# Destination indices turned to rows before their store, in a three-layer graph network with a segment maximum

### What is the reference?

```python
# x: 100000 x 256 f32; src, dst: 25000 edges; 3 layers
for l in range(3):
    xi = x[src]
    xj = x[dst]
    e = relu((xj - xi) @ thetas[l].T + xi @ phis[l].T)
    agg = segment_max(e, src, num_segments=N)
    agg = where(agg < -1e+30, 0.0, agg)
    mu, var = agg.mean(axis=0), agg.var(axis=0)
    x = relu((agg - mu) * rsqrt(var + 1e-5) * gammas[l] + betas[l])
return layernorm(x_in + x)
```

### Which lines change?

The four columns per tile of a group are no longer stored as they stand. When four groups (16 tiles) have been picked, TensorE transposes their 16 columns of `half_dst` into a corner of `row_ps`, ScalarE copies the 16 rows of 128 values to a new buffer `dst_t`, and one store per four groups writes 16 pieces of 512 bytes. Whatever writes to `row_ps` next waits for that copy, and the loads of `dst_row` wait for the store of their batch. The broadcast of the places goes to 128 partitions; the one-hot still uses 125. In layer 1 ScalarE copies the rows of group g - 3 out of `row_ps` between the gathered and the own columns of group g, where it did so behind all columns and the signs. Some semaphores of the preparation are merged into one that counts.

```diff
-        place_b = sb("place_b", [EPP, BROAD, GE], f16, layering)
+        place_b = sb("place_b", [P, BROAD, GE], f16, layering)
+        dst_t = sb("dst_t", [4 * G, 2, P], f32, layering)
...
+        BATCH = 4
+
+        def batch_ended_by(g):
+            return g // BATCH if 0 <= g < NG and (g % BATCH == BATCH - 1 or g == NG - 1) else None
+
+        def tiles_of(batch):
+            return slice(BATCH * G * batch, min(BATCH * G * (batch + 1), NT))
...
-        def dst_out_of(g):
-            return dst_out[g % 2], 16 * (g // 2 + 1)
+        def dst_out_of(batch):
+            return dst_out[batch % 2], 16 * (batch // 2 + 1)
...
-                    sp.dma_start(place_b[:, g % BROAD, :], place_row[g * GE:(g + 1) * GE].partition_broadcast(EPP)).then_inc(place_in[g % BROAD], 16)
-
-                def store_dst(g):
-                    sp.wait_ge(dst_ready, g + 1)
-                    if g >= 2:
-                        sp.wait_ge(*dst_out_of(g - 2))
-                    with nc.allow_non_contiguous_dma(reason="a column of each tile"):
-                        sp.dma_start(dst_row[g * GE:(g + 1) * GE].rearrange("(j p) -> p j", p=P), half_dst[:, G * g:G * g + G]).then_inc(dst_out[g % 2], 16)
+                    sp.dma_start(place_b[:, g % BROAD, :], place_row[g * GE:(g + 1) * GE].partition_broadcast(P)).then_inc(place_in[g % BROAD], 16)
+
+                def store_dst(batch):
+                    sp.wait_ge(dst_kept, batch + 1)
+                    tiles = tiles_of(batch)
+                    sp.dma_start(dst_row[tiles.start * P:tiles.stop * P].rearrange("(t p) -> t p", p=P),
+                                 dst_t[0:tiles.stop - tiles.start, batch % 2, :]).then_inc(dst_out[batch % 2], 16)
 
                 def load_dst(g):
-                    sp.wait_ge(*dst_out_of(g))
+                    sp.wait_ge(*dst_out_of(g // BATCH))
...
-                    for g in range(AHEAD_DST - 1):
-                        store_dst(g)
...
-                            if g + AHEAD_DST - 1 < NG:
-                                store_dst(g + AHEAD_DST - 1)
+                            if batch_ended_by(g + AHEAD_DST - 1) is not None:
+                                store_dst(batch_ended_by(g + AHEAD_DST - 1))
...
+                    def keep_dst(batch):
+                        tiles = tiles_of(batch)
+                        act.wait_ge(dst_turned, batch + 1)
+                        if batch >= 2:
+                            act.wait_ge(*dst_out_of(batch - 2))
+                        nc.scalar.copy(dst_t[0:tiles.stop - tiles.start, batch % 2, :], row_ps[0:tiles.stop - tiles.start, 3, 0:P]).then_inc(dst_kept, 1)
...
+                        if more and g >= 3:
+
+                            keep_rows(g - 3)
                         act.wait_ge(*i_in_of(layer, g))
...
                     if one:
+                        keep_dst(0)
                         gathered_columns(0)
...
+                            if batch_ended_by(g + AHEAD_DST) is not None:
+                                keep_dst(batch_ended_by(g + AHEAD_DST))
                             if g + 2 < NG:
                                 gathered_columns(g + 2)
...
-                            if more and g:
+                            if more and g + 2 >= NG:
                                 keep_rows(g - 1)
...
+                def turn_dst(batch):
+                    tiles = tiles_of(batch)
+                    pe.wait_ge(dst_picked, min(NG, BATCH * (batch + 1)))
+                    nc.tensor.transpose(row_ps[0:tiles.stop - tiles.start, 3, 0:P], half_dst[:, tiles], ident[:]).then_inc(dst_turned, 1)
...
                             pe.wait_ge(dst_picked, min(NG, g + 2 + AHEAD_DST))
+                            pe.wait_ge(dst_kept, min(NG - 1, g + 1 + AHEAD_DST) // BATCH + (1 if batch_ended_by(min(NG - 1, g + 1 + AHEAD_DST)) is not None else 0))
...
+                        turn_dst(0)
                         turn_j(0)
...
-                                pe.wait_ge(dst_picked, g + AHEAD_DST)
-                                if g >= 2:
+                                if g < 2:
+                                    pe.wait_ge(dst_picked, g + AHEAD_DST)
+                                    pe.wait_ge(dst_kept, 1)
+                                else:
                                     pe.wait_ge(row_ready[0], g - 1)
                                 look_up_dst(g + AHEAD_DST)
...
+                            if batch_ended_by(g + AHEAD_DST) is not None:
+                                turn_dst(batch_ended_by(g + AHEAD_DST))
...
-                    nc.vector.tensor_scalar(hot[:, g % 2, :], place_b[:, g % BROAD, :], kcol[0:EPP, 0:1], None, ALU.is_equal).then_inc(hot_ready, 1)
+                    nc.vector.tensor_scalar(hot[:, g % 2, :], place_b[0:EPP, g % BROAD, :], kcol[0:EPP, 0:1], None, ALU.is_equal).then_inc(hot_ready, 1)
```

More of the change, by code:

```diff
@@ L213, in gnn_program @@
             "s_const", "s_pool", "s_dve", "s_sort", "word_turned", "s_raw", "s_out", "edge_ready", "edge_turned")
[L214 to L219, removed]
+        (place_ready, place_out, pens_ready, pens_out, tiles_ready, tiles_turned, src_cols, table_ready) = sems(
+            "place_ready", "place_out", "pens_ready", "pens_out", "tiles_ready", "tiles_turned", "src_cols", "table_ready")
+        SOURCES, LOWS, PUTS_TO, ENDS = 1, 2, 3, 4
+        (hot_ready, dst_found, dst_picked, dst_ready, dst_turned, dst_kept, side_ready, pos_found, pos_picked, pos_ready) = sems(
+            "hot_ready", "dst_found", "dst_picked", "dst_ready", "dst_turned", "dst_kept", "side_ready", "pos_found", "pos_picked", "pos_ready")
         w_in, w_t, w_ev, pen_clear, var_ready, sd_ready, bn_ready = sems("w_in", "w_t", "w_ev", "pen_clear", "var_ready", "sd_ready", "bn_ready")
@@ L630, in turn @@
                         ins.then_inc(signal_, 1)
-                    pe.wait_ge(src_ready, 1)
-                    turn(0, src_turned)
+                    pe.wait_ge(tiles_ready, SOURCES)
+                    turn(0, tiles_turned)
                     nc.tensor.matmul(edge_ps[:, 0:1], down[:], here[:, WC:WC + 1], start=True, stop=True)
                     nc.tensor.matmul(edge_ps[:, 1:2], up[:], here[:, 1:2], start=True, stop=True).then_inc(edge_turned, 1)
-                    pe.wait_ge(lo_ready, 1)
-                    turn(1, lo_turned)
+                    pe.wait_ge(tiles_ready, LOWS)
+                    turn(1, tiles_turned)
                 def look_up_dst(g):
@@ L750, in layer_ @@
                             if g == 0:
-                                pe.wait_ge(put_ready, 1)
+                                pe.wait_ge(tiles_ready, PUTS_TO)
                                 for h in range(2):
                                     ins = nc.tensor.transpose(tp[2][:, h * TC:(h + 1) * TC], cols[0:TC, 2, h * P:(h + 1) * P], ident[0:TC, 0:TC])
-                                ins.then_inc(put_turned, 1)
-                                pe.wait_ge(ends_ready, 1)
-                                nc.tensor.matmul(ahead_ps, down[:], ends[:, 0, :], start=True, stop=True).then_inc(ends_turned, 1)
+                                ins.then_inc(tiles_turned, 1)
+                                pe.wait_ge(tiles_ready, ENDS)
+                                nc.tensor.matmul(ahead_ps, down[:], ends[:, 0, :], start=True, stop=True).then_inc(tiles_turned, 1)
+                        turn_dst(0)
                         turn_j(0)
@@ L952, in masks @@
                     link(nc.vector.tensor_tensor(here[:, mid], part[:], high_i, ALU.add))
-                    nc.vector.tensor_scalar(cols[:, 0, :], here[:, mid], -1.0, float(N - 1), ALU.add, ALU.min).then_inc(src_ready, 1)
+                    nc.vector.tensor_scalar(cols[:, 0, :], here[:, mid], -1.0, float(N - 1), ALU.add, ALU.min).then_inc(tiles_ready, 1)
                     link(nc.vector.tensor_single_scalar(low_i, whole, ROW - 1, ALU.bitwise_and))
-                    nc.vector.tensor_copy(cols[:, 1, :], low_i).then_inc(lo_ready, 1)
-                    dve.wait_ge(src_turned, 1)
+                    nc.vector.tensor_copy(cols[:, 1, :], low_i).then_inc(tiles_ready, 1)
+                    dve.wait_ge(tiles_turned, SOURCES)
                     nc.vector.tensor_copy(by_tile(gat_src[:]), turned_tiles(0)).then_inc(src_cols, 1)
@@ L963, in masks @@
                     nc.vector.tensor_scalar(pen_start[:], prev[:], START_PENALTY, None, ALU.mult).then_inc(pens_ready, 1)
-                    dve.wait_ge(lo_turned, 1)
+                    dve.wait_ge(tiles_turned, LOWS)
                     link(nc.vector.tensor_copy(by_tile(lo_col[:]), turned_tiles(1)))
@@ L969, in masks @@
                     make_hot(0)
-                    nc.vector.scalar_tensor_tensor(cols[:, 2, :], flag[:], SKIP, here[:, mid], ALU.mult, ALU.add).then_inc(put_ready, 1)
+                    nc.vector.scalar_tensor_tensor(cols[:, 2, :], flag[:], SKIP, here[:, mid], ALU.mult, ALU.add).then_inc(tiles_ready, 1)
```

(5 more changed lines are left out.)

### Where does the old version spend its time?

How to read it: one execution, slowest core, us unless ns; L and a number is a source line. 1 busy time by engine, 2 the same in 40 slices (tenths; PEclk the granted TensorE clock), 3 DMA queues, 4 the chain that set the end, 5 groups by cost and what they waited for, 6 DMA issues and landing times. The chain is left out here.

```text
span 2408.1 us, 31728 instructions
## 1 busy us (share of the span) xinstructions
PE 1952.2 (81%) x9250; PEld 1390.5 (58%) x9284; DVE 1772.7 (74%) x4900; ACT 1556.3 (65%) x3174; POOL 972.5 (40%) x1003
## 2 busy tenths in 40 slices
PE   1248788788778688888887999998989989899974
PEld 0137667666667566666775888885444444444443
DVE  7737667766666677777776999997777777777743
ACT  0014444444445577777776899996888888888864
POOL 0345556655554433333332766660122112211246
PEclk9869889998899799999998999998999999999988
DMA  1389999999998566666665677774999999999984
GB/s 30 103 168 219 207 215 226 238 200 220 203 220 232 180 219 223 223 223 219 213 215 199 220 235 230 230 230 186 398 416 416 409 405 409 413 409 404 407 320 138
DMA packets 238122, 618.28 MB, mean 257 GB/s; under 512 B 56789, under 2 KB 116207, under 8 KB 237566
## 3 DMA queue, kind: packets, MB, share of 16 engines
q1 hardware_dynamic: 190910, 490.63, 62.1%
q0 software_dynamic: 47040, 125.62, 18.6%
HBM read 335.44 MB, written 283.58 MB: 257 GB/s over the span
## 5 line engine op out<-in xcount | busy, mean ns | idle before, releaser
L454 POOL DMA_INDIRECT fresh<-agg_rows,gat_pos x392 | 398.3, 1016 | 472.5 <-issue 333.5
L686 PE MATMUL v_ps<-x_high,w_high 128*128 128x512 f32 x1176 | 498.1, 424 | 1.9 <-DVE x_low L1005 1.9
L687 PE MATMUL v_ps<-x_low,w_high 128*128 128x512 f32 x1176 | 477.5, 406 | 0.0
L688 PE MATMUL v_ps<-x_high,w_low 128*128 128x512 f32 x1176 | 475.4, 404 | 0.0
L1017 DVE TENSOR_TENSOR_SCAN top<-mask,top,v_ps 128x512 f32<-128x512 bf16 x294 | 376.0, 1280 | 131.0 <-PE v_ps L688 121.1
L1254 PE MATMUL sum_ps<-xb,ident 128*128 128x512 f32 (+1 forms) x784 | 413.2, 609 | 61.0 <-ACT xb L1351 29.2
L1351 ACT ACTIVATE xb<-sum_ps,shiftb,rstdb 128x256 f32<-128x256 f32 (+1 forms) x784 | 371.2, 568 | 60.0 <-DVE shiftb L1327 60.0
L1233 POOL DMA_INDIRECT out_dram<-slot,put_src x168 | 165.3, 984 | 554.1 <-SPq L1177 308.0
L454 POOL DMA_INDIRECT own<-in_x_dram,gat_src x196 | 185.5, 946 | 317.2 <-issue 218.5
L1313 DVE BATCH_NORM_STATS2 bstatsb<-sum_ps 128x6 f32<-128x256 f32 (+1 forms) x784 | 272.2, 415 | 5.4 <-PE sum_ps L1255 2.7
L1254 PEld LDWEIGHTS sum_ps<-xb,ident 128*128 128x128 f32 (+1 forms) x784 | 139.1, 190 | 221.4 <-DMA xb<-in_x_dram 93.8
(11 more groups left out here) (195 smaller groups left out, 3002.5 us busy)
## 6 DMA issues: line engine op xcount, KB each, us to landing
xb<-in_x_dram SPq DMA_DIRECT2D x130, 768.0 KB, 10.5
out_dram<-xb SPq DMA_DIRECT2D x130, 768.0 KB, 11.1
agg_cols<-agg SPq DMA_DIRECT2D x147, 512.0 KB, 4.3
agg_rows<-rows SPq DMA_DIRECT2D x98, 512.0 KB, 5.6
own<-agg_cols SPq DMA_DIRECT2D x98, 512.0 KB, 5.4
own_rows<-own SPq DMA_DIRECT2D x49, 512.0 KB, 19.7
own_f<-agg_cols SPq DMA_DIRECT2D x49, 512.0 KB, 10.5
slot<-own_rows SPq DMA_DIRECT2D x42, 512.0 KB, 11.7
```

Source lines behind the costliest of these rows:

```text
L454: nc.gpsimd.indirect_dma_start(to[:, g % FILLS, j, :], None, from_[:, :], bass.IndirectOffsetOnAxis(ap=places[:, t:t + 1], axis=0)).then_i ...
L686: nc.tensor.matmul(to[:, :], w_high[:, s, k, out_m], x_high[:, b, s, k, :], start=(start and k == 0), stop=False)
L687: nc.tensor.matmul(to[:, :], w_high[:, s, k, out_m], x_low[:, b, s, k, :], start=False, stop=False)
L688: ins = nc.tensor.matmul(to[:, :], w_low[:, s, k, out_m], x_high[:, b, s, k, :], start=False, stop=((one and s == 1 or not one and s == 0) ...
```

### How fast was the old version?

| | before |
|---|---|
| median of three runs | 2413.45 us |
| the profiled execution's own time | 2409.89 us |
| its span | 2408.1 us |
| TensorE busy in the span | 1952.2 us (81%) |
| VectorE busy | 1772.7 us (74%) |
| ScalarE busy | 1556.3 us (65%) |
| GpSimd busy | 972.5 us (40%) |
| packets of transfers | 238122, 618.28 MB |
| of these under 512 B | 56789 |

### What happened to the run time?

Faster: a run takes 7.5% less time than it did.

The kernel after took 2227.11 us (median of four runs, 2222.37 to 2239.71) against 2413.87 us of the kernel before beside it: ratio 0.925, 95% interval 0.9186 to 0.9314, or 187 us less.

The account below looks back on a forecast made before the run. It took the transfers to bound layer 0. From 2413 us it took 100 for layer 0 and 15 for layer 1's earlier copy of rows, and added 5 for the new round: near 2300 us, range 2230 to 2375.

Parts of the forecast that it names:

- Transfers bound layer 0: In layer 0 from 400 to 600 us, transfer engines' share 0.99 and 1.01 while moving 210 and 225 GB/s.
- A piece costs some 146 ns: Layer 0's destination stores: 140 us of 16 engines over 15,360 packets of 4 bytes, some 146 ns apiece.
- The transfers were to need 8.7 us per group: In layer 0, what the transfers would allow per group without the small pieces, about 8.7 us where a group took 13.3.
- The period of a group would become 11.2 us: In layer 0, 11.2 us per group after the change; 2.1 us less times 49 is about 100 us.
- added gaps: In layer 0, gaps from one PSUM buffer shared by transposes, ScalarE and VectorE, beyond TensorE's 10.7 us; 11.2 us expected.
- Layer 1's earlier copy of rows is worth 15 us: In layer 1, look-ups that waited 36.4 us for the copy are released; own columns come a microsecond later; 15 us saved.
- The new round of transpose, copy and wait costs 5 us: The round per four groups, and a later start of the first gathered transposes, cost about 5 us.
- The strongest way to the other side: Transposes and gathers bound; the new round stalls some 2 us in each of 13 batches: 2440 us; slower by over 1%: 0.06.

Follow-up runs that it names:

- spare stores: The kernel after with one more store per group, 512 pieces of 4 bytes into a row that nothing reads or waits for until the layers are over: 2376.42 us.

### Why was the prediction right in its mechanism and too small in its size?

The main cause: in layer 0 the stores of the destination columns in pieces of 4 bytes, 512 per group of 512 edges, kept the transfer engines full, and the gathers that TensorE waits for came late. With just these stores put back into the changed kernel, to a row that nothing reads, layer 0 ended at 783.4 us instead of 634.9, which is 148.5 us of the 153.4 us that the change had saved there, and the kernel took 2376 us instead of 2227. The second cause: in layer 1 the earlier copy of rows took some 20 us off TensorE's waits.

The Trainium skill, in "DMA: Bandwidth & Descriptors", section Specifications, gives 512 B as the least transfer for line rate and says that the engine reads, modifies and writes below that. The runs agree that pieces of 4 bytes are dear (150 ns each, with what they delay), and the store of 16 pieces of 512 bytes landed in 3.6 us; by what mechanism the small ones cost so much, no run here shows.

- **Transfers bound layer 0: right.** The transfer engines' share was 0.97 to 1.05 from 150 to 700 us; without the pieces it is 0.79 to 0.83 from 150 to 600 us, at 272 to 286 GB/s, where the kernel before moved 210 to 225 in the windows from 300 to 600 us.
- **A piece costs some 146 ns: right as a price of all that it delays.** This was worked out ahead of the change, from layer 1's rate per share. Putting the pieces back gave 150 ns by the packets of SP's queue alone, and some 180 ns with the gathers' packets. It is not the time that a piece occupies an engine: a 4-byte packet took 9 ns in the median, and the time shows in some 800 packets of 1 to 4 KB beside the pieces that took over 1 us, where the changed kernel has 11 in 300 us. The transfers were to need 8.7 us per group without them; 0.82 of 10.3 us is 8.4.
- **The period of a group would become 11.2 us: this is the term that was mis-sized.** It became 10.3 us (29 groups in 300 us), and 0.9 us times 49 is 44 us. The forecast took TensorE's busy time of the slowed kernel, 10.7 us per group, as its need, and added gaps. But that busy time had been read at a granted clock of 0.88 to 0.95 of full speed: a part of the stretch lay at 1.2 GHz and the rest at 2.4 GHz, while TensorE idled some 20 of 100 us, mostly for gathers (41.9 of 56 us from 300 to 600 us). In the changed kernel the idle time is 5 of 100 us, the granted clock 0.98 to 1.00, a matmul that had taken 450 ns takes 415 ns, and TensorE is busy 95% of 10.3 us, 9.8 us per group. 10.7 us times 0.92, the clock of the slowed stretch, would have given 9.8 us; that the clock accounts for all of it is this sum and no run of its own. And there was almost no gap to add: of the 18.8 us that TensorE idles from 300 to 600 us, 16.9 are waits for gathered rows, and the buffer that transposes, ScalarE and VectorE share, for which the forecast had added gaps, hardly shows. Of the 74 us by which the forecast saving of 113 us was too small, this term is 44 and layer 1 about 16.
- **Layer 1's earlier copy of rows is worth 15 us: right way, too small.** With the copy put back behind the columns, layer 1 took 516.0 us, against 487.3 to 498.8 us with it early; the kernel took 2247 us against 2225 to 2227. So it gives 17 to 29 us by the traces and 20 to 22 by the medians. The forecast's reason holds only in part: the wait for the copy (36.4 us in 20 waits) is gone, but the look-ups now wait 41.8 us for the signs that ScalarE computes. It gains because with the late copy TensorE idled another 24.2 us before the same look-ups: 62.4 us in all became 41.8.
- **The new round of transpose, copy and wait costs 5 us: not measured by itself, and about right by the trace.** In the changed kernel, 300 to 600 us, TensorE spent 2.2 us on these transposes and idled 1.9 us before the look-ups that wait for the copy, 4.1 us in 29 groups or at most some 7 us in 49; the first gathered transposes started at 110.1 us, where it had been 111.5. While the transfers are full it costs nothing that shows: with the pieces put back into the changed kernel layer 0 ended at 783.4 us, and with only the places widened in the kernel before, which lacks the round, at 785.0 us.
- **The strongest way to the other side, that the pieces only fill time in which the engines wait anyway: refuted.** With the pieces alone put back, layer 0 took 148.5 us longer.
- **What the prediction left out: the width of the broadcast of places.** In the kernel before, 128 partitions instead of 125 saved 41 us (ratio 0.984, 0.978 to 0.990) beside a median of 2443 us, in one set of runs on one chip; in another set the kernel before took 2414 us with 125, so that its own medians differ by 29 us. In the kernel without the pieces, going back to 125 left the time at 2235 us against 2225 to 2227, which the runs can't tell apart. As far as these runs go, it counts when the transfer engines are full, and not when they have a fifth to spare.

The same page of the Trainium skill, section "Why a DMA increments its semaphore by 16 and not by 1", says that a transfer is spread over the largest number of engines up to 16 that divides the outer dimension of both sides; by that, 125 partitions would go to 5 engines and 128 to 16. The 41 us agree with it, and so do the packet counts. The spare stores of 512 pieces add 528 packets under 512 B each, 512 and 16 more, as if each of 16 engines closed its share with a small packet. With 128 partitions instead of 125, the kernel without the pieces has 539 more of these over its 49 loads of places, 11 per load, and 16 less 5 is 11. The trace has no single engines, so that which of them carried the places isn't shown.

### What carries over to other kernels?

Where the transfer share stands at 1.0 while the rate is far below what another stage reaches, compare the two at equal share: the time left over, divided by the packets that carry few bytes, prices a small piece with all that it delays, and here that price (146 ns) was met by measurement (150 to 180 ns). The pieces' own rows don't show it: they took 9 ns each, and the time lay in other packets. To say where the time ends, look at the clock at which the next engine's busy time was read: here TensorE's 10.7 us per group at a granted clock of 0.92 became 9.8 us at 0.99, once it no longer waited for gathers. And where one wait is taken away, look for the one behind it: in layer 1 the wait for the copy gave way to one for the signs, and what counts is the idle time of both. Turning a column to rows on TensorE before a store took one transpose of 0.27 us and one copy of 0.26 us per four groups, and saved 2,032 pieces.

### What did the runs show beside this?

The kernel before is much less steady than the kernel after. Its runs lay from 2394 to 2462 us, with medians of 2414, 2443 and 2442 us in three sets of runs, and two of its traces differ by 55 us in layer 0 and by 3 us behind it; the kernel after lay from 2215 to 2240 us, with medians of 2227 and 2225 us in two of them. What the change is worth therefore depends on the set of runs in which it is measured: 187 us in the first set, 216 us in the third.
